# GpSimd waits ahead of every second edge gather for the pair of gathers four places back

### Which function is being tuned?

```python
def gcn_conv(x, src, dst, w, W, b, n):
    xw = x @ W
    deg = segment_sum(w, dst, num_segments=n)
    dinv = where(deg > 0, rsqrt(deg), 0.0)
    norm = dinv[src] * w * dinv[dst]
    return segment_sum(xw[src] * norm[:, None], dst, num_segments=n) + b

out = relu(gcn_conv(layernorm(x), src, dst, w, W1, b1, n))
out = gcn_conv(out, src, dst, w, W2, b2, n)
out = relu((out - mean) * rsqrt(var + eps) * gamma + beta + layernorm(x))
x = x + out
# then: softmax gate, top 2 of 8 experts, each gelu(x @ w1 + b1) @ w2 + b2
```

### Which lines change?

Ahead of every gather of an even place, from the fifth of a layer on, GpSimd waits until the pair of gathers whose first lies four places back has landed. At most four gathers are then under way. The number, order and size of the gathers stay, and so does all that the other engines do.

```diff
+        AHEAD = 4
...
                             for j in range(GT):
                                 n, t = k % 2 * GT + j, (DG + k) * GT + j
+                                if j % 2 == 0 and k * GT + j >= AHEAD:
+                                    back_k, back_j = divmod(k * GT + j - AHEAD, GT)
+                                    pool.wait_ge(gathered[(back_k % 2 * GT + back_j) // 2],
+                                                 32 * (GG // 2 * layer + back_k // 2 + 1))
                                 pool.indirect_dma_start(
                                     G[:, n * D:(n + 1) * D], None, y_tab[layer],
                                     bass.IndirectOffsetOnAxis(srcT[:, t:t + 1], 0)).then_inc(gathered[n // 2], 16)
```

### What does the profiler show before the change?

One profiled execution on the slowest core, in us unless ns is written; L12 is line 12 of the kernel. 1 busy time (PEld: TensorE's weight loads), 2 busy tenths in 40 slices (PEclk: granted clock), 3 DMA queues, 4 the chain that ended last, 5 costly groups with the idle time before them and its releaser, 6 DMA issues.

```text
span 2789.7 us, 33767 instructions
## 1 busy us (share of the span) xinstructions
PE 2078.1 (74%) x10594; PEld 1509.2 (54%) x10595; DVE 899.9 (32%) x2676; ACT 395.9 (14%) x1060; POOL 1697.0 (61%) x1679
## 2 busy tenths in 40 slices
PE   0364249888878877676788888888887473899998
PEld 0251024555555546565455555555555372899997
DVE  7970001112112123332122322222223687233332
ACT  1610000000000001110000000000000365344443
POOL 2887732566666666665665666565666554566665
PEclk9985569999998987887799899988998655999999
DMA  9992013555555543334454554444456323688885
GB/s 314 336 313 95 27 53 124 150 156 151 162 151 155 158 120 114 106 117 130 146 154 148 145 157 145 142 147 138 145 159 192 97 66 124 167 210 210 212 210 138
DMA packets 263543, 431.40 MB, mean 155 GB/s; under 512 B 38801, under 2 KB 147024, under 8 KB 263280
## 3 DMA queue, kind: packets, MB, share of 16 engines
q1 hardware_dynamic: 180591, 253.79, 28.6%
q0 software_dynamic: 81088, 173.80, 24.2%
q10 hardware_dynamic: 1728, 2.13, 0.2%
HBM read 339.36 MB, written 91.16 MB: 154 GB/s over the span
## 4 chain that ended last, share of the span: by engine, by line
PE 51%; issue 15%; another core or an unknown queue 15%; DVE 13%; DMA 4%; POOL 1%; DVEq 1%; SPq 0%; ACT 0%; POOLq 0%; ACTq 0%
PE psum L1476 20%; PE psum L1511 15%; PE psum L1630 5%; PE psum L1638 5%; DVE arena L1091 3%; PE psum L1435 3%; DMA out_dram<-ACC 2%; DVE edge_cols L1182 1%; PE psum L1621 1%; DVE stats L1188 1%; DVE ACC L895 1%; DVE X L1185 1%; DMA arena<-pair_weights 1%; DVE ACC L1291 0%
## 5 line engine op out<-in xcount | busy, mean ns | idle before, releaser
L571 POOL DMA_INDIRECT arena<-conv_rows,edge_cols x1120 | 1064.1, 950 | 723.3 <-issue 336.7
L1476 PE MATMUL psum<-arena,X 128*128 128x512 f32 x1568 | 839.9, 658 | 174.4 <-issue 114.0
L1511 PEld LDWEIGHTS psum<-arena 128*128 128x128 f32 x4480 | 636.6, 208 | 427.6 <-issue 417.5
L1511 PE MATMUL psum<-arena 128*128 128x128 f32 x4480 | 677.3, 294 | 229.1 <-issue 215.4
L1476 PEld LDWEIGHTS psum<-arena,X 128*128 128x128 f32 x1568 | 299.4, 209 | 457.9 <-issue 425.5
L1115 DVE TENSOR_TENSOR ACC<-ACC,psum 128x256 f32 x80 | 33.6, 420 | 904.4 <-PE psum L1511 504.2
L556 POOL DMA_INDIRECT pair_weights<-scale_b,mean_b x224 | 252.4, 1127 | 118.4 <-issue 67.9
L1091 DVE TENSOR_SCALAR arena<-iota,edge_cols 128x128 f32<-128x128 f32 x1120 | 294.7, 369 | 6.1 <-issue 6.0
L646 POOL DMA_INDIRECT out_dram<-ACC x105 | 166.3, 1583 | 109.3 <-DMA out_dram<-ACC 80.2
L1630 PE MATMUL psum<-ACC,arena 128*128 128x128 f32 x1680 | 208.3, 277 | 0.2 <-DVE ACC L1324 0.2
L1630 PEld LDWEIGHTS psum<-ACC,arena 128*128 128x128 f32 x1680 | 199.5, 195 | 0.6 <-issue 0.6
(11 more groups left out here) (284 smaller groups left out, 1375.5 us busy)
## 6 DMA issues: line engine op xcount, KB each, us to landing
arena<-pair_weights SPq DMA_DIRECT2D x329, 256.0 KB
arena<-in_L_ffn_W_dram SPq DMA_DIRECT2D x113, 512.0 KB, 8.3
pair_weights<-zeros SPq DMA_DIRECT2D x4, 12544.0 KB, 44.3
arena<-conv_rows,edge_cols POOLq DMA_INDIRECT x1120
arena<-pair_weights SPq DMA_DIRECT2D x9, 1792.0 KB
conv_rows<-X SPq DMA_DIRECT2D x14, 896.0 KB
X<-in_x_dram SPq DMA_DIRECT2D x12, 896.0 KB
rows_for_experts<-ACC SPq DMA_DIRECT2D x7, 910.0 KB, 4.3
```

Source lines behind the costliest of these rows:

```text
L571: pool.indirect_dma_start(G[:, n * D:(n + 1) * D], None, y_tab[layer], bass.IndirectOffsetOnAxis(srcT[:, t:t + 1], 0)).then_inc(gathered[n ...
L1476: ins = m.matmul(bank(6 + c, BW), X[:, t * D + c * P:t * D + (c + 1) * P], table, start=(t == 0), stop=(t == NT - 1))
L1511: ins = m.matmul(bank(2 * (k % 2) + c, P), G[:, n * D + c * P:n * D + (c + 1) * P], S[:, n * P:(n + 1) * P], start=(j == 0), stop=(j == GT ...
```

### What were the times without the change?

| | before |
|---|---|
| median of 3 runs | 2798.8 us (2792.4 to 2801.55) |
| profiled execution | 2791.52 us, span 2789.7 us |
| GpSimd (POOL) busy | 1697.0 us, 61% |
| of that L571, the edge gathers, x1120 | 1064.1 us, 950 ns each; idle before them 723.3 us |
| TensorE (PE) busy | 2078.1 us, 74% |
| L1511, gathered rows by S, x4480 | 677.3 us; idle before them 229.1 us, "issue" 215.4 us of it |
| L1476, dense products, x1568 | 839.9 us |
| the two stretches with edge gathers | 461.9 to 2166.2 us of the span |

### Did it help?

The kernel needs nearly the same time, 0.39% more.

| | before | with the change |
|---|---|---|
| median of 29 runs each | 2799.7 us (2785.1 to 2812.8) | 2815.8 us (2785.7 to 2857.7) |
| ratio to before | | 1.0039, 95% interval 1.0021 to 1.0057 |
| profiled execution | 2791.5 us | 2831.3 us |
| from the first to the last gather, layer 1 / layer 2 | 821.5 / 863.0 us | 856.2 / 876.0 us |

The kernel is slower by about 0.4%, and its times spread over 72 us where those of before spread over 28. The ratio counts only runs within 1.5% of their kernel's fastest, which leaves out slow runs of the change, its profiled one among them; the medians of all 29 runs stand 1.0058 apart, 16.1 us. The profiled execution of the change lies 15 us above its median, so it shows more of the effect than a usual run.

What follows compares the result with a forecast made beforehand. It took GpSimd's 14 issues per group plus the 3 us stand behind them as the path, 80 times; late waits of 16 us, partly given back by TensorE, made 2798.8 + 12, about 2811 us, between 2785 and 2865.

Steps and rivals of the forecast that it cites:

- GpSimd's issue and the 3 us behind it add up, so time lost inside the 14 issues lies on the path: Gathered stretches: a group's 14 issues, 17.3 us, plus about 3 us standing make 20.6 us; time lost inside counts 80 times.
- one row, of 13 matmuls: TensorE at a group's end: last 13 matmuls run only from 1183.89, 2.5 us after the last gather's issue ended.
- the sum as it was made: Whole kernel: late waits charged at 80 x 0.2 = 16 us, some given back by TensorE; 2798.8 + 12, about 2811 us.
- A wait that is already met costs nothing: Seven waits added per group: in the experts' stage a gather behind two waits starts after the same 0.30 us.
- A gather lands about 3 us after its issue, so the wait is just met; one late wait of 0.2 us a group, 16 us: Waits inside groups: the next gather would issue 3.75 us after the awaited pair's later one; 80 x 0.2 = 16 us charged.
- its crowd: Start of most groups: the pair tables' loads crowd the DMA engines; crowded gathers took 3.94 and 4.62 us.
- The other side: Group ends: fewer gathers in flight shorten the 3 us stand by a fifth, 80 x 0.6 = 48 us; faster: chance 0.16.

Runs made afterwards that it cites:

- the pause alone: Kernel before plus one wait alone, ahead of each group's first gather, for the last pair of the group before: 2826.8 us, ratio 0.9966 (0.9948 to 0.9984).

### Why the time was forecast rightly, and for a partly wrong reason

**The sign and the size.** Forecast were 2811 us, 12 us more than before; measured were 2815.8 us, 16 us more by the medians and 11 us by the ratio of 1.0039. The step that failed is how a late wait becomes time: it was taken to add its own length, and it costs through the group of gathers behind it.

**The main cause.** With the change some groups of 14 gathers begin with no pause ahead of them. In a profile of the change (a run of 2831 us, longer than most) 11 of 74 groups did, each behind a group with a wait 0.73 us late or more, and took 27.1 us each where a group took 21.1 us before; the other 63 took 20.8 us. That is 66 - 20 = 46 us, all by which the 74 groups grew. TensorE crawls in these groups, it starts single matmuls 0.7 us or a multiple of that apart: 13 matmuls in 15 us, against 76 in 15 us behind a pause, though its operands are there. With a wait put at the middle of every fourth group alone, which makes the next group start with no pause, the kernel took 2.8% longer, 79 us or about 4 us for each wait of 2.25 us, and those next groups took 26.9 us. With the change's waits and the first wait of each group moved to the last pair issued, which keeps a pause at the start of every group, no such group was left and the ratio to before was 0.986 on another chip.

**"GpSimd's issue and the 3 us behind it add up, so time lost inside the 14 issues lies on the path": wrong.** It was read from one row, of 13 matmuls that start 2.5 us behind the end of the last issue. They are not the group's last 13: the first of them ends the sum that GpSimd waits for (it alone carries the signal in the trace), the other twelve run on past GpSimd's next start at 1184.73. The reading that the runs bear out is that TensorE's matmuls come free when the gathers pause, wherever the pause lies. A late wait inside a group takes its time out of the 3 us at the end: with a wait in the middle of every fourth group alone, 2.25 us at the mean, the groups with it took 19.9 us and usual ones 21.2 us. With one wait in the middle of every group, 159 us in all on GpSimd, the kernel was 0.7% faster, where the sum as it was made would give 159 us more.

**"A wait that is already met costs nothing": right.** With the same waits aimed eight places back, where none was late in the profile, the ratio was 1.000 (0.998 to 1.002).

**"A gather lands about 3 us after its issue, so the wait is just met; one late wait of 0.2 us a group, 16 us": close for the landing, too small for the waits.** The landings put the last of a pair 2.58 us after the start of its issue at the median and 3.75 us at the 95th percentile. The Trainium skill, DMA: Bandwidth & Descriptors, section on the anatomy of one DMA on the gpsimd path, gives a fit of 2.0 us and the bytes at 436 GB/s, an estimate of 2.3 us for these 128 KB; the median here is 0.3 us above it, and the fit says nothing of the tail. It is the tail that matters: 46 waits were late, by 37.1 us together, over twice the 16 us charged, and not one of 0.2 us in each group but uneven, from 0.2 to 3.7 us. 19 of them stood ahead of a group's fifth gather, near its start, where the forecast put its crowd. That the kernel lost only 11 to 16 us is luck of errors against each other: the waits were larger than forecast, but they are first absorbed, and only some cost, through the group behind.

**The other side, "TensorE's crawl comes from the gathers in flight, fewer of them free it, 2750 us": half right.** The link is there: with a pause kept at the start of every group the change's waits made the kernel 1.4% faster, 39 us on that chip, near the 48 us that this rival was priced at. But the waits at four places back don't make fewer gathers fly in general, since 2.6 us of landing at 1.25 us a gather is two to three in flight anyway. They only now and then make a pause, at a place where it upsets the one that helped.

**The spread.** Which waits are late is chance, and so is how many groups are left without a pause: 11 in a run of 2831 us, 7 in one of 2807 us. This fits the spread of 72 us over 29 runs against 28 us before; two profiles are too few to show it.

**What stays open.** No run shows what TensorE lacks while it crawls. Its weight loads crawl with its matmuls, each "issue", and instruction packets are rare (one in the 15 us of the crawl). The Trainium skill, SBUF — State Buffer, section on its two separate sides, says that TensorE's port never waits on anyone; if it holds, the gathers' writes into the buffer are not what stops it, and no run here tests it. Nor was GpSimd's issuing told apart from the transfers themselves: a pause stops both. Open is also why the change with the pause kept beats the pause alone (0.986 in 4 runs against 0.997 in 10, on one chip): late waits as extra pauses are a possible reason, and weren't tried by themselves. The change without the kept pause was not run on that chip, where the kernel before is 1.2% slower; so that the kept pause is what turned the change's loss into a gain is likely, and not shown.

### What carries over to other kernels?

A stand of an engine can be doing work: the 3 us at the end of each group looked like waste and was what let TensorE run the next group. Before a wait is put into a regular loop, look at which pauses the loop already has, and after it compare the periods of single iterations, not only sums or means: the busy times and the median group (20.4 us before and after) hardly moved here, and 11 groups of 27 us held the whole loss. Waits on a transfer are set by its slow tail, not by its median.

### What did the runs show of the hardware?

- While GpSimd issues indirect gathers one behind the other (128 rows of 1 KB every 1.25 us), TensorE ran some 70 matmuls at full pace after the last pause (median about 70 in the groups of before; 68 in 14 us behind a pause with a wait in every fourth group) and then one every 0.7 us or a multiple of it, with a granted clock of 0.56 to 0.61 over the long crawls. In the kernel before full pace came back 2.5 us after the last issue had ended, at the median; behind the long crawls with a wait in every fourth group it took about 3.6 us.
- What runs out is a count of matmuls, it seems, and not a time or a number of gathers. At the start of the first layer of the kernel before, where 60 of the first 74 matmuls are wide ones (128x512), which take longer, GpSimd issued 25 gathers with no pause between them, and TensorE kept its pace through 30 us and these 74 matmuls before it crawled. That is one place in one trace:

```profile
core 0: us, PE busy (x) PEld busy (x) DVE busy (x) ACT busy (x) POOL busy (x), PEclk, DMA share, GB/s
461.80:492.30 30.50, 27.54 (x74) 13.04 (x74) 5.29 (x18) 0.00 (x0) 23.13 (x25) 1.00 0.43 125
```

- A pause of 1.4 us between two issues was enough: in one group, with such a pause ahead of its fifth gather, TensorE went through from 794 to 824 us of the span without a crawl.
- The last of a pair of gathers of 128 KB landed 2.58 us after the start of its issue at the median, 3.75 us at the 95th and over 5 us at the 99th percentile, and in all kernels of this study within 0.2 us of the first two.
